# The reciprocal of the softmax column sums moved one period ahead in VectorE's order, and a weight split moved to GpSimd

### What is the reference?

```python
qkv = data @ W_qkv + b_qkv                     # q, k, v: [n, 1024, 16, 64]
scores = jnp.einsum('nqhd,nkhd->nhqk', q, k)
attention = jax.nn.softmax(scores / jnp.sqrt(jnp.float32(HD)), axis=3)
out = jnp.einsum('nhql,nlhd->nqhd', attention, v).reshape(n, l, DIM)
return out @ W_out + b_out
```

### What was edited?

VectorE takes the reciprocal of the column sums of a half in period 2 of the four periods (0 to 3) of the half that follows (between that period's two maxima), where it took it in period 3. The remainder `w_lo` of the weights of the pair after next is computed by GpSimd, ahead of the normalising in the odd halves, where VectorE computed it in the last period of a pair. The operations, their shapes and their number stay the same.

```diff
             for n, (first, second, early, late) in enumerate(every):
                 for name in first:
                     fetch(name)
-                if n % UNIT_PERIODS == 3 and 7 <= n < 7 + UNIT_PERIODS * NORMAL:
-                    invert((n - 7) // UNIT_PERIODS)
+                if n % UNIT_PERIODS == 2 and 6 <= n < 6 + UNIT_PERIODS * NORMAL:
+                    invert((n - 6) // UNIT_PERIODS)
                 for name in second:
                     fetch(name)
-                if n % PERIODS == 7 and n // PERIODS + 2 <= LAST:
-                    split_weights(n // PERIODS + 2)
                 for name in early + late:
                     fetch(name)
                 if n == PAIRS * PERIODS - 1:
@@
             for half in range(HALVES):
                 heads = slice(0, 1 if half == HALVES - 1 else 2)
                 for kt in range(1, KEY_TILES):
+                    if kt == 7 and half % 2 and half // 2 + 2 <= LAST:
+                        pool.wait_ge(s["w_hi_ready"], half // 2 + 3)
+                        nc.gpsimd.tensor_tensor(w_lo[:, :, :], w_raw[:, :, :], w_hi[:, :, :].bitcast(F32), ALU.subtract
+                                                ).then_inc(s["w_split"], 1)
                     if kt == 7 and 0 < half <= NORMAL:
                         normalise(half - 1)
                     u = half * KEY_TILES + kt
```

### Where does the old version spend its time?

One profiled execution on the slowest core, in us unless ns is written; L12 is line 12 of the kernel. 1 busy time (PEld: TensorE's weight loads), 2 busy tenths in 40 slices (PEclk: granted clock), 3 DMA queues, 4 the chain that ended last, 5 costly groups with the idle time before them and its releaser, 6 DMA issues.

```text
span 483.8 us, 7719 instructions; the slowest of 8 cores (480.7 to 483.8 us)
## 1 busy us (share of the span) xinstructions
PE 456.0 (94%) x2909; PEld 242.9 (50%) x2909; DVE 285.8 (59%) x545; ACT 255.2 (53%) x384; POOL 317.5 (66%) x187
## 2 busy tenths in 40 slices
PE   3989999999999999999999999999997999978995
PEld 2555454545445454545545445444553463534895
DVE  6775565656556565646566565665469445693433
ACT  4764556555565546555555655645444655422654
POOL 4448777896978699598969979897985936000000
PEclk9999999999999999999999999999999979999998
DMA  3200000201020200104110100100003900000000
GB/s 109 44 13 0 2 13 22 59 3 34 2 44 2 35 24 8 34 2 83 2 34 25 12 24 2 35 2 23 22 2 84 262 4 1 2 0 0 2 1 11
DMA packets 30936, 13.08 MB, mean 27 GB/s; under 512 B 17450, under 2 KB 27828, under 8 KB 30900
## 3 DMA queue, kind: packets, MB, share of 16 engines
q1 hardware_dynamic: 30900, 12.60, 11.6%
HBM read 12.34 MB, written 0.19 MB: 26 GB/s over the span
## 4 chain that ended last, share of the span: by engine, by line
PE 82%; DVE 11%; ACT 3%; issue 1%; DMA 1%; POOL 1%; SPq 0%; DVEq 0%; POOLq 0%
PE pv L410 25%; PE scores L389 15%; PE mx L343 9%; DVE maxima L791 4%; PE misc L321 3%; PE misc L447 3%; DVE stats_half L1041 2%; PE misc L420 2%; PE misc L323 2%; PE scores L395 2%; PE misc L322 2%; PE A_half L1597 2%; PE B_half L1597 1%; PE B_half L1469 1%; DVE y L836 1%
## 5 line engine op out<-in xcount | busy, mean ns | idle before, releaser
L1031 POOL TENSOR_TENSOR key_sum<-key_sum,probs 128x1024 f32<-128x1024 f32 (+1 forms) x96 | 223.0, 2323 | 20.9 <-ACT probs L642 10.3
L791 DVE TENSOR_REDUCE maxima<-mx 128x2 f32<-128x1024 f32 x120 | 146.8, 1223 | 97.1 <-PE mx L343 97.0
L642 ACT ACTIVATE probs<-scores 128x1024 f32<-128x1024 f32 x128 | 124.3, 1023 | 84.6 <-PE scores L389 72.2
L410 PE MATMUL pv<-probs,v 128*64 128x512 f32 x512 | 123.7, 605 | 0.0
L343 PE MATMUL mx<-ka,q_hi 64*128 64x512 f32 x248 | 63.5, 508 | 2.3 <-DVE maxima L791 0.9
L410 PEld LDWEIGHTS pv<-probs,v 128*64 128x64 f32 x512 | 31.1, 136 | 57.4 <-issue 46.1
L389 PE MATMUL scores<-q_hi,kd_hi 64*128 64x512 f32 x256 | 54.0, 417 | 0.0
L389 PE MATMUL scores<-q_lo,kd_hi 64*128 64x512 f32 x256 | 50.7, 390 | 0.0
L389 PE MATMUL scores<-q_hi,kd_lo 64*128 64x512 f32 x256 | 50.6, 389 | 0.0
L343 PEld LDWEIGHTS mx<-ka,q_hi 64*128 64x128 f32 x248 | 23.4, 185 | 43.3 <-DVE maxima L791 23.1
L1031 POOL TENSOR_TENSOR key_sum<-probs 128x1024 f32<-128x1024 f32 (+1 forms) x16 | 36.9, 2308 | 5.5 <-ACT probs L642 5.5
(11 more groups left out here) (341 smaller groups left out, 649.8 us busy)
## 6 DMA issues: line engine op xcount, KB each, us to landing
inv_sum<-inv_sums SPq DMA_DIRECT2D x28, 128.0 KB, 3.2
w_raw<-in_L_ffn_W_dram SPq DMA_DIRECT2D x8, 256.0 KB, 6.3
w<-in_L_ffn_W_dram SPq DMA_DIRECT2D x8, 256.0 KB, 7.0
w_raw<-in_L_attn_W_qkv_dram SPq DMA_DIRECT2D x8, 128.0 KB, 3.2
sum_cols<-row_sum SPq DMA_DIRECT2D x56, 1.0 KB, 1.7
x<-in_L_attn_data_dram SPq DMA_DIRECT2D x4, 128.0 KB, 3.0
probs<-in_L_attn_W_qkv_dram SPq DMA_DIRECT2D x2, 256.0 KB, 5.9
w_out<-in_L_attn_W_out_dram SPq DMA_DIRECT2D x1, 512.0 KB
```

The source lines that it names most:

```text
L410: last = nc.tensor.matmul(pv[HALF[h], :], v[:, kt, cols], probs[:, u % RING, h, :], start=kt == 0, stop=kt == KEY_TILES - 1)
L642: nc.scalar.activation(probs[:, u % RING, :, :], scores[u % 2][:, :, :], ACT.Exp, scale=HD ** -0.5).then_inc(s["exp_done"], 1)
L791: nc.vector.tensor_reduce(maxima[:, i // 2, :, i % 2], mx[:, :, :], X, ALU.max).then_inc(s["mx_free"], 1)
L1031: nc.gpsimd.tensor_tensor(key_sum[half % 2][:, heads, :], old, probs[:, u % RING, heads, :], ALU.add).then_inc(s["keys_added"], 1)
```

### How long did it take before?

| | before |
|---|---|
| time, median of 3 runs | 485.75 us (483.71 to 486.02) |
| profiled execution, its own time | 485.83 us |
| its span | 483.8 us |
| TensorE busy | 456.0 us (94%) |
| VectorE busy | 285.8 us (59%) |
| ScalarE busy | 255.2 us (53%) |
| GpSimd busy | 317.5 us (66%) |
| mean granted TensorE clock of the cores | 0.990 to 0.992 |
| share of TensorE in the chain that ended last | 82% |
| share of VectorE in that chain | 11% |
| GpSimd's idle time ahead of `heads_out`, put down to the DMA of `inv_sum`, 14 times | 32.3 us of 32.5 us |

### Did it help?

Run time went up by 3.7%.

The changed kernel takes 503.14 us (median of 4 runs, 502.24 to 504.58), against 485.41 us for the kernel before, measured beside it: a ratio of 1.0367, 95% interval 1.0346 to 1.0389. It is 17.7 us slower. The clock is not what makes the 17.7 us: the mean granted TensorE clock is 0.990 to 0.992 on the cores of the profiled execution before and 0.989 to 0.995 after, and the cores at exactly 0.992 have a median span of 482.2 us before and 499.6 us after, 17.4 us more.

What follows compares the result with a forecast made beforehand. The prediction took TensorE, busy for 94% of the span, to bound the kernel where the change acts. To the time before it added 13 x 1.4 = 18 us, less one microsecond possibly regained: 503 us, range 494 to 510.

Steps and rivals of the forecast that it cites:

- The main cause: VectorE, working in order, waits at the earlier reciprocal for the column sums; TensorE then waits for misc, about 1.4 us a half.
- the split of the weights was off the path: Moving the split to GpSimd frees 1.11 us of VectorE every second half, but VectorE then idled 0.96 us: no gain.
- GpSimd's shorter wait for the inverse sums would bring nothing: An earlier reciprocal shortens GpSimd's waits for inverse sums, put at 32.5 us, but TensorE does not stand behind them.
- the sums land too late for the new place: Copies of the column sums land at about 216.2 us, while VectorE would now ask for them at 213.8 us.
- 13 of the 14 halves pay: Every attention half but the last, which has neither q_lo nor kd_lo, loses time: 13 x 1.4 = 18 us.
- all 13 pay at the output projection: In each paying half TensorE stands still before the output projection, which needs misc, for about 1.4 us.
- The cost of a half: TensorE stands still about 1.4 us per half: q_lo 1.6 us later, against a slack of only 0.2 us.
- delay of q_lo: On VectorE, q_lo, which frees misc, ends near 218.4 us where it ended at 216.76: 1.6 us later.
- slack before the projection: TensorE's output projection, begun at 216.95 us right behind the weighing, can absorb only 0.2 us of delay in misc.
- The allowance of one microsecond given back elsewhere: One microsecond of the whole kernel's loss may come back in other waits.

### Why was the prediction right, and which terms in it were off?

The forecast was 503 us, and 503.14 us was measured. The main cause is the one that it named: VectorE, which works in order, now stands at the reciprocal until the copies of the column sums have landed. Its next maximum slips, and so does the read of misc behind it; misc is a bank that TensorE uses for several things in turn, and VectorE reads it by making `q_lo` or `kd_lo`, a remainder of a projection. TensorE waits for misc to be read, in 12 halves before the output projection. In the trace VectorE stands at the reciprocal for 34.3 us in 14 halves, where it stood for nothing before. With the reciprocal in the same period but behind the read of misc, the kernel took 485.67 us, the time of the kernel before (485.41 us); with the reciprocal moved and the split of the weights left on VectorE, it lost at least as much as with the full change (a ratio of 1.0404 against 1.0367).

- That the split of the weights was off the path while VectorE made it held: with that move alone the kernel took 486.19 us, a ratio of 1.0007 (0.9993 to 1.0021).
- That GpSimd's shorter wait for the inverse sums would bring nothing held as well (the wait was 32.3 us in 12 waits; the forecast's 32.5 us is GpSimd's whole idle time ahead of the normalising). With the reciprocal in the same period behind the read of misc, that wait falls from 32.3 to 5.8 us and the time stays the same; with the full change GpSimd waits for exponentials instead, 62.1 us where it was 10.0 us.
- That the sums land too late for the new place held: the last of the four copies was expected to land 1.1 us behind the end of their issues (1.7 us of flight, of which 0.6 us pass during the issue itself). In the kernel after the issues end at 224.38 us and the reciprocal starts at 225.56 us, 1.18 us behind them. The Trainium skill, in "DMA: Bandwidth & Descriptors", section "Rules for kernel authors", advises issuing a DMA early, computing, and waiting on its semaphore late. The traces agree: waited for ahead of the second maximum, these copies cost VectorE 2.36 us or more in every half, and behind that maximum and one read of misc they cost nothing in all but one half, and there 0.6 us.
- That 13 of the 14 halves pay held: TensorE waits for q_lo 6 times and for kd_lo 7 times in the kernel after. That all 13 pay at the output projection did not: the first of them has none yet, and its wait (1.12 us) stands ahead of a product for the bias that also needs misc.
- The cost of a half, forecast as 1.6 us of delay of q_lo less 0.2 us of slack before the projection, came out, but two terms were too large and cancelled. In one half read in full, q_lo ended 1.57 us behind the start of the weighing before and 3.02 us after, so the delay is 1.45 us and not 1.6: the delayed maximum and q_lo run back to back (225.68 to 227.51, 1.83 us), where the forecast added 2.0 us. The slack is some 0.04 us and not 0.2: from the end of q_lo to the projection 0.15 us pass even when TensorE waits (227.51 to 227.66), and only the rest of the 0.19 us seen before was slack. The difference in this half is 1.41 us. It is one of the dearer halves; the median of the 13 is 1.31 us, and 13 x 1.31 = 17.0 us, against 17.4 us measured between cores of the same granted clock. On the profiled core the 13 differences add up to 17.8 us, 0.8 us of it from one half in which the sums came late.
- The allowance of one microsecond given back elsewhere isn't shown. The forecast added 13 x 1.4 = 18 us and took this one off, so its closeness to the measured time (0.14 us) is partly luck: a cost of a half that was 0.1 us too high, 13 times, stood against an allowance that no wait in the traces bears out.

The loss is not in proportion to VectorE's wait. With the sums brought in two copies in place of four, VectorE's wait falls from 2.45 to 1.23 us in the half shown and the kernel takes 487.36 us. In the kernel before VectorE stood idle for 0.60 us ahead of the second maximum and 0.38 us ahead of q_lo; the first 1.0 us of waiting fills that time, and only what goes beyond reaches TensorE.

### What carries over to other kernels?

Before a consumer is moved forward in the order of an engine, work out when its data land and compare that with the moment at which the engine would now ask; if it must stand, look at what is queued behind it and which engine waits for that. A small instruction of 0.2 us on an engine that is 59% busy can hold the bottleneck when it stands ahead of the read of a shared bank. A wait that vanishes on an engine which only follows the bottleneck, here 32 us on GpSimd, is no gain.

### What did the runs show that was not expected?

The copies of the column sums cost their issue one by one: four take 2.44 us of SyncE and two 1.16 us, for the same 4 KB in all, so fewer and wider copies brought the reciprocal forward by 1.2 us. The Trainium skill, in "DMA: Bandwidth & Descriptors", section "Rules for kernel authors", advises one transfer over all partitions in place of two over halves. The traces agree with that direction as far as four against two show it, by the time of issue; no run here brings the sums in one copy.

The remainder of the weights (`w_lo`, the split that moved) took VectorE 0.42 us where GpSimd was idle (at 29.79 us of the kernel before), and 1.10 to 1.54 us in its six other calls. In each of the six GpSimd was in the middle of an addition, and VectorE ended 0.28 to 0.29 us after it: at 200.58 us it met an addition that ended at 201.41 us, and it ended itself at 201.69 us. GpSimd takes 0.74 us for the same work. The Trainium skill, in "SBUF — State Buffer", section "SBUF: two separate sides", says that a VectorE operation with two inputs in SBUF and a GpSimd operation that reads SBUF exclude each other and that the later one waits. These six calls agree with that; no run here changes that overlap alone.
